# The first layer's own term inside adjacency blocks, and a reciprocal row spread by TensorE

## Chip, cores and metric

One Trainium2 chip, all 8 cores. Every core runs the same program on its own 2 of the 16 batch elements; the cores exchange nothing. The metric is the device time of the slowest core in microseconds (us). Five engines matter: PE (TensorE, matmuls), DVE (VectorE), ACT (ScalarE), POOL (GpSimd) and SP (SyncE, which issues DMAs). Each runs its own instructions in order and meets the others at semaphores.

## The reference

Four graph layers, each behind a layer norm and a relu, each added to x (16 x 512 nodes x 128 features), all over one 512 x 512 adjacency. Cut to what the change touches:

```python
def layer_0(x, A, ...):                       # attention, then a GIN step with an MLP
    h = x @ Wp + bp
    scores = leaky_relu(s_src[:, :, None] + s_dst[:, None, :], 0.2)
    attn = softmax(where(A <= 0, lowest, scores))
    h_gat = relu(layernorm((attn * A) @ h, gat_g, gat_b))
    h_agg = A @ h_gat
    h_gin = (1.0 + eps) * h_gat + h_agg        # the own term
    z = relu(layernorm(h_gin @ W1 + b1, mlp_g, mlp_b))
    return relu(z @ W2 + b2 + h_gat)
def layer_2(x, A, weight, bias):              # Chebyshev, K = 3
    d = sum(A, axis=-1) ** (-0.5)
    L = eye - d[:, None] * A * d[None, :]
    T2 = 2.0 * (L @ L) - eye
    return relu(sum_k(T_k @ x @ weight[k]) + bias)
h = relu(layernorm(x)); x = x + layer_0(h, A)
h = relu(layernorm(x)); x = x + layer_1(h)    # attention weights from the edge list
h = relu(layernorm(x)); x = x + layer_2(h, A)
h = relu(layernorm(x)); x = x + layer_3(h, A) # pair attention
```

## The kernel before

A core holds everything in SBUF. Nodes are cut into T = 4 tiles of P = 128; N = 512. Its 2 batch elements are called q = 0 and q = 1. A step of one batch element is written with its number, as `gin.0` or `gin.1`; a step without a number (such as `recip_row`) prepares something both share.

The order of every engine is a list written out by hand, `ORDER`, with one list each for "pool", "act", "dve" and "pe". `run(key, step, prepare)` walks the list and emits each entry. Nothing else orders the work. An engine that reaches an entry whose semaphore isn't up yet stands still, and all that is behind it in the list stands too. The PSUM banks are fixed: `bank_a`, `bank_b` and `bank_c` for each q, and `prep0` and `prep1` for the shared work.

The steps that the change and the prediction touch, in their order of time:

- Scores and attention. `scores_t` on DVE (L908) and ACT (L497), `exp_t` on ACT (L503), `weigh_t` (PE transposes at L1319, DVE multiplies by the adjacency at L925), `heads_t` on PE (L1326), `project` on PE. A filler of matmuls on ones (L1123) stands between them.
- Edge list for layer 1 (shared). DVE: `pick` and `pick_ends` (L687), `edge_args` (L699), `edge_max` (L704), `column_counts` (L814), later `number`, `one_hot`, `edge_scale`, `late_diag` (L801), `edge_low` (L805). PE: `edge_turn`, then `att_0` to `att_3` (L1220, L1222), read by ACT (L449) and DVE.
- End of attention. DVE: `heads_stats` (L837), `heads_join` (L846), `heads_gain` (L948), `heads_var` (L942, 128x4), `heads_root`, `heads_shift` (L961). ACT: `gat_out` (L507, L508) makes the f16 high part and the f32 value; POOL's `gat_low` (L379) makes the low part.
- `gin` on PE: h_gat times the adjacency, three passes over the 4 tiles in f16 (high times high, high times low, low times high) with 512 columns each at L1264, L1265 and L1275. The own term (1 + eps) h_gat comes as 12 extra matmuls of 128 columns against a scaled identity, `own_eye`, in two f16 parts (L1269, L1273).
- The adjacency's f16 parts: ACT's `adj_high0` and `adj_high1` (L420), POOL's `adj_low0` and `adj_low1` (L362).
- Degrees: ACT sums the rows (L429), DVE makes the roots and f16 parts, and PE spreads them over all partitions: `deg_row` (L1237) and `root_row` (L1246). ACT copies them out (L458). `recip_row` on DVE (L626) then takes the reciprocal of the whole 128x512 row. Its only reader is `lap` of layer 2 (L1016), some 20 us later.
- MLP: `mlp_in` on PE, `mlp_stats` and `mlp_join` on DVE, `f_root` on ACT (two instructions, L412 and L413) and then on DVE (L854, L857, L860), `mlp_shift` on DVE (L878), `mlp_apply` on ACT (L484), `mlp_turn` on PE (L1280) and ACT (L516), `mlp_base` on PE (L1352) and `mlp_out` on PE and DVE (L974).
- Layer 1 begins with DVE's `l1_stats` and ends its preparation with PE's `l1_turn` (L1280).
- Layer 2: `l2_out_a` and `l2_out_b` on DVE (L1024), `l2_self` on POOL (L391), `l1_bias` on POOL (L384) for layer 1's end.

```python
if own:
    for t in range(T):
        for part in range(2):
            pe.matmul(b[:, t * P:(t + 1) * P], h[:, 0, t], own_eye[:, part], start=False, stop=False)
```

Of the kernel before, what the change touches and what calls it, by code (L numbers as in the profile page):

```python
# [31 lines left out]
WARM_UP = (11, 6)  # L32
ATT_SHARED = 2
COUNT_TILES, DEGREE_TILES, EDGE_TILES, MASK_TILES, SCORE_TILES, EXP_TILES, WEIGH_TILES, HEAD_TILES = (
    tuple(f"{name}_{t}" for t in range(4))
    for name in ("counts", "degrees", "edges", "gat_mask", "scores", "exp", "weigh", "heads"))
# [16 lines left out]
        degrees_0 heads_root.0 degrees_1 degrees_2 degrees_3 degree_root gat_out.0 edge_exp heads_root.1
        gin.0 deg_row gat_out.1 f_root.0 root_row gin.1 edge_high mlp_apply.0 att_0 mlp_turn.0 f_root.1
        att_1 mlp_apply.1 att_2 m_root.0 mlp_turn.1 att_3 l1_apply.0 l1_high.0 att_own m_root.1 off.0
        l1_apply.1 l1_high.1 n_root.0 off.1 l2_apply.0 l2_high.0 l2_turn.0 n_root.1 u_high.0 l2_apply.1
        l2_high.1 l2_scale_a.0 l2_scale_b.0 l2_turn.1 p_root.0 u_high.1 l3_apply.0 l2_scale_a.1
# [4 lines left out]
        x_stats.0 own_share x_join.0 own_eye x_stats.1 s_root.0 x_join.1 x_apply.0 x_shift.0
        score_weights s_root.1 centre x_shift.1 x_apply.1 edges_0 pair_weights gat_mask_0 edges_1 biases
        gat_mask_1 edges_2 bias_low edges_3 gat_mask_2 scores_0.0 score_src.0 scores_1.0 gat_mask_3
        count16 scores_2.0 scores_3.0 row_starts negmax.0 row_ends pick negmax2.0 late_0 pick_ends
        scores_0.1 scores_1.1 score_src.1 scores_2.1 weigh_0.0 weigh_1.0 recip.0 scores_3.1 weigh_2.0
        edge_args negmax.1 late_1 recip2.0 negmax2.1 weigh_3.0 late_2 edge_max column_counts late_4
        heads_stats.0 weigh_0.1 heads_join.0 heads_gain.0 heads_var.0 weigh_1.1 weigh_2.1 heads_root.0
        weigh_3.1 heads_shift.0 edge_max2 recip.1 own_eye_low degrees edge_negmax degree_high
        degree_roots recip2.1 late_rows heads_stats.1 ordinal heads_join.1 degree_low heads_var.1  # L70
        heads_gain.1 root_high heads_root.1 root_low cap heads_shift.1 edge_sum number edge_sum2
        mlp_stats.0 edge_recip mlp_join.0 edge_recip2 late_share one_hot edge_scale late_w_high f_root.0
        late_w_low mlp_shift.0 late_none late_diag edge_low mlp_stats.1 mlp_join.1 recip_row f_root.1
        mlp_shift.1 mlp_out.0 l1_stats.0 l1_join.0 att_2 m_root.0 l1_shift.0 att_3 l1_apply.0 att_own
        mlp_out.1 l1_low.0 l1_stats.1 l1_join.1 own.0 m_root.1 l1_shift.1 l1_apply.1 l1_out.0 l1_low.1
        l2_stats.0 l2_join.0 own.1 n_root.0 l2_shift.0 l2_apply.0 l2_low.0 l1_out.1 l2_stats.1 l2_join.1
        lap.0 n_root.1 column_none l2_apply.1 late_mask u_low.0 l2_shift.1 l2_out_a.0 l2_low.1
        l3_stats_a.0 l2_out_b.0 lap.1 l3_stats_b.0 l3_join.0 p_root.0 l3_apply.0 u_low.1 pair_masks
        l3_shift.0 l2_out_a.1 l3_stats_a.1 l2_out_b.1 l3_stats_b.1 l3_join.1 pair_late2.0 p_root.1
        l3_shift.1 l3_apply.1 pair_mask_a.0 pair_max_a.0 pair_negmax_a.0 pair_mask_b.0 pair_max_b.0  # L80
        pair_negmax_b.0 pair_sum_a.0 pair_sum2_a.0 pair_recip_a.0 pair_mask_a.1 pair_late2.1
        pair_scale_a.0 pair_max_a.1 pair_sum_b.0 pair_negmax_a.1 pair_mask_b.1 pair_sum2_b.0
        pair_max_b.1 pair_recip_b.0 pair_sum_a.1 pair_negmax_b.1 pair_scale_b.0 pair_sum2_a.1
        pair_sum_b.1 pair_recip_a.1 pair_shares.0 pair_scale_a.1 late_feats.0 pair_sum2_b.1
        pair_recip_b.1 pair_shares.1 pair_scale_b.1 late_feats.1 late_low.0 l3_out_a.0 late_low.1
        l3_out_b.0 l3_out_a.1 l3_out_b.1""".split(),
    "pe": """
# [1429 lines left out]
```

## Time and profile before

| what | value |
|---|---|
| runs of the kernel | 103.47, 103.84, 114.08 us; median 103.84 |
| the profiled execution | 103.91 us |
| its span (slowest core, 6) | 102.2 us; all cores 100.3 to 102.2 us |
| PE busy | 93.0 us, 91% of the span |
| DVE busy | 83.6 us, 82% |
| ACT busy | 63.6 us, 62% |
| POOL busy | 18.4 us, 18% |

The span runs from the first instruction to the last of one core. The profiled execution took 1.7 us more than its span; that is what lies around it. The granted TensorE clock was full on core 6 all along. All times below are of core 6.

In a row of the timeline the first number is the start, the second how long it lasted from the first start to the last end. An instruction of an engine starts before the one ahead of it has ended, so what an instruction costs its engine is the distance to the next start, and not its length.

### The profile page before, as it was taken

What the parts mean: (1) busy time and instruction counts of PE and PEld (TensorE: products, weight loads), DVE (VectorE), ACT (ScalarE), POOL (GpSimd) and SP (SyncE); (2) the same over time, 40 slices, a digit from 0 to 9 for tenths busy, and PEclk for the clock granted to TensorE, in tenths of its full rate; (3) what the DMA queues carried; (4) which work ended last, traced back from release to release, by engine and by line L of the source; (5) the groups of instructions that cost most, each with busy time, mean ns of one, the idle gap of its engine ahead of it and who ended that gap; (6) DMA issues with size and microseconds to landing.
All of it is one profiled execution on the core that took longest, in us unless ns stands there. A gap on an engine that the chain in (4) does not pass through costs nothing.

```text
span 102.2 us, 2275 instructions; the slowest of 8 cores (100.3 to 102.2 us)
## 1 busy us (share of the span) xinstructions
PE 93.0 (91%) x755; PEld 70.7 (69%) x755; DVE 83.6 (82%) x372; ACT 63.6 (62%) x170; POOL 18.4 (18%) x33
## 2 busy tenths in 40 slices
PE   3999999999989999989599999999999969899950
PEld 1337786789879676677275675769959958689940
DVE  2396789999999999999999969589196957989960
ACT  3134699999997964779596454812742184689400
POOL 7700000493520404000222300040040000000000
PEclk9999999999999999999999999999999999999999
DMA  2989980000000000000000000000000000000033
GB/s 43 261 131 246 402 323 19 0 0 0 3 0 6 0 3 0 0 6 0 0 0 0 0 0 0 6 0 3 0 0 6 0 0 0 0 3 0 0 104 108
DMA packets 2179, 4.28 MB, mean 42 GB/s; under 512 B 372, under 2 KB 1016, under 8 KB 2040
## 3 DMA queue, kind: packets, MB, share of 16 engines
q1 hardware_dynamic: 1880, 4.00, 13.2%
q8 instruction: 6, 0.10, 0.5%
q10 hardware_dynamic: 288, 0.14, 0.4%
q14 instruction: 5, 0.04, 0.1%
HBM read 3.61 MB, written 0.52 MB: 40 GB/s over the span
## 4 chain that ended last, share of the span: by engine, by line
PE 58%; DVE 29%; ACT 6%; issue 4%; POOL 1%; DVEq 0%; POOLq 0%
PE bank L1123 10%; PE bank L1258 8%; PE bank L1326 4%; PE bank L1452 4%; PE bank L1319 3%; DVE recip_row L626 3%; PE bank L1280 3%; PE bank L1264 3%; PE bank L1275 3%; PE bank L1265 3%; DVE g_pt L884 2%; DVE s_t L961 2%; PE bank L1463 2%; PE bank L1292 2%; PE bank L1442 2%
## 5 line engine op out<-in xcount | busy, mean ns | idle before, releaser
L1123 PE MATMUL bank<-ones 128*128 128x512 f16 x33 | 10.7, 481 | 1.6 <-POOL eps_col L328 1.6
L1123 PEld LDWEIGHTS bank<-ones 128*128 128x128 f16 x33 | 3.8, 120 | 7.0 <-issue 4.2
L1326 PE MATMUL bank<-s_h,g_pt 128*128 128x128 f32 x64 | 7.7, 279 | 0.4 <-DVE g_pt L925 0.4
L1326 PEld LDWEIGHTS bank<-s_h,g_pt 128*128 128x128 f32 x64 | 7.3, 192 | 0.8 <-DVE g_pt L925 0.8
L362 POOL TENSOR_TENSOR adj_hl<-adj_t,adj_hl 128x1024 f16<-128x1024 f32 x2 | 4.3, 2143 | 17.4 <-ACT adj_hl L420 17.4
L1258 PEld LDWEIGHTS bank<-w,s_e 128*128 128x128 f32 x48 | 6.1, 192 | 1.1 <-issue 0.5
L1258 PE MATMUL bank<-w,s_e 128*128 128x128 f32 x48 | 6.6, 281 | 0.1
L1264 PE MATMUL bank<-adj_hl,s_e 128*128 128x512 f16 x16 | 6.1, 380 | 0.0
L1265 PE MATMUL bank<-adj_hl,s_e 128*128 128x512 f16 x16 | 6.1, 380 | 0.0
L503 ACT ACTIVATE s_e<-s_e,s_s 128x512 f32<-128x512 f32 x8 | 5.7, 712 | 0.0
L391 POOL TENSOR_TENSOR s_t<-s_e,deg_row 128x512 f32<-128x512 f32 x2 | 2.5, 1270 | 16.9 <-ACT s_e L531 16.9
L925 DVE TENSOR_TENSOR g_pt<-bank,adj_t 128x512 f32<-128x512 f32 x8 | 5.3, 684 | 0.2 <-PE bank L1319 0.2
L384 POOL TENSOR_TENSOR x_b<-x_all,rows 128x512 f32<-128x512 f32 x2 | 2.9, 1460 | 13.7 <-DVE x_all L974 13.7
L1024 DVE TENSOR_TENSOR x_all<-g_pt,x_all 128x256 f32<-128x256 f32 x4 | 2.5, 628 | 3.5 <-ACT g_pt L538 3.5
L908 DVE CUSTOM_DVE_ANT_0 s_t<-bank,gat_mask 128x512 f32<-128x512 f32 x8 | 5.3, 680 | 0.0
L497 ACT ACTIVATE s_e<-s_t,s_s 128x512 f32<-128x512 f32 x8 | 5.2, 714 | 0.0
L1280 PE MATMUL bank<-ident,g_pt 128*128 128x128 f32 x24 | 3.7, 276 | 0.7 <-DVE g_pt L884 0.7
L1452 PE MATMUL bank<-s_e,s_t 128*128 128x128 f32 x32 | 4.2, 280 | 0.0
L1319 PE MATMUL bank<-ident,s_e 128*128 128x128 f32 x32 | 4.2, 275 | 0.0
L1275 PE MATMUL bank<-adj_hl,s_e 128*128 128x512 f16 x16 | 4.1, 380 | 0.0
L379 POOL TENSOR_TENSOR s_e<-g_hg,s_e 128x512 f16<-128x512 f32 x2 | 2.3, 1157 | 9.4 <-ACT g_hg L508 9.4
L561 ACT ACTIVATE s_t<-s_t,p_s 128x256 f32<-128x256 f32 x8 | 3.9, 495 | 0.0
(316 smaller groups left out, 273.5 us busy)
## 6 DMA issues: line engine op xcount, KB each, us to landing
adj_n<-adj_rows SPq DMA_DIRECT2D x4, 256.0 KB, 8.2
adj_t<-adj_cols SPq DMA_DIRECT2D x1, 1024.0 KB, 8.9
w<-weights SPq DMA_DIRECT2D x1, 576.0 KB, 9.9
x_all<-x SPq DMA_DIRECT2D x2, 256.0 KB, 3.5
...
cols<-columns ACTq DMA_DIRECT2D x1, 4.0 KB, 3.5
```

Source lines behind the costliest of these rows:

```text
L503: act.activation(s_e[:, q, t], s_e[:, q, t], ACT.Exp, bias=s_s[:, q, 4, t:t + 1], accum_out=s_s[:, q, 5, t:t + 1]).then_inc(S["s_exp"], 1)
L908: dve.tensor_tensor_reduce(out=s_t[:, q, t], in0=bank_b[q][:], in1=gat_mask[:, t], scale=1.0, scalar=FLOAT_MIN, op0=ALU.add, op1=ALU.max, ...
L925: dve.tensor_tensor(g_pt[:, q, :, t * P:(t + 1) * P], tiled(weigh_bank[q][t][:]), adj_t[:, :, t * P:(t + 1) * P], ALU.mult).then_inc(S["g_ ...
L1123: pe.matmul(b[:], ones16[:], ones16[:].unsqueeze(1).broadcast_to([P, T, P]), start=True, stop=True)
L1258: ins = pe.matmul(b[:, c], f[:, c], m, start=(first and t == 0), stop=(last and t == T - 1))
L1264: pe.matmul(b[:], h[:, 0, t], m[:, 0, t], start=(t == 0), stop=False)
L1265: pe.matmul(b[:], h[:, 0, t], m[:, 1, t], start=False, stop=False)
L1275: ins = pe.matmul(b[:], h[:, 1, t], m[:, 0, t], start=False, stop=(t == T - 1))
L1280: ins = pe.transpose(b[:, t * P:(t + 1) * P], src[:, t], ident[:])
L1319: ins = pe.transpose(weigh_bank[q][t][:, j * P:(j + 1) * P], s_e[:, q, t, j * P:(j + 1) * P], ident[:])
L1326: ins = pe.matmul(bank_a[q][:, t * P:(t + 1) * P], g_pt[:, q, j, t * P:(t + 1) * P], s_h1[:, q, j], start=(j == 0), stop=(j == T - 1))
L1452: ins = pe.matmul(bank_b[q][:, c], p_e[:, q, j, c], p_g[:, q, j], start=False, stop=(j == T - 1 and t == TH - 1))
```

## The change

1. The own term goes into the adjacency's diagonal blocks. DVE makes `own_eye` once, in f32. POOL's new `own_sum` adds it to the four diagonal blocks (128x512), ACT's new `own_high` takes their f16 high part and POOL's new `own_low` the low part. `gin` reads the diagonal block of each tile from `adj_own` and the rest from `adj_hl`, so each 512 column matmul is cut into 2 or 3 pieces, and the 12 extra matmuls are gone.
2. The reciprocal row. DVE takes the reciprocal of the 128x4 degrees, makes two f16 parts of it, PE spreads them with 8 matmuls (`recip_row`) and ACT copies the result out. The 128x512 reciprocal on DVE is gone.
3. A new order of all four lists. `mlp_base.0` stands ahead of `gin.1`; `pair_masks` stands earlier on DVE, `l1_bias.1` behind `l2_self.0` on POOL, and the entries in front are in another order.

```diff
-                elif name == "recip_row":
-                    dve.wait_ge(S["deg_row"], 1)
-                    done(dve.reciprocal(recip_row[:], deg_row[:]), "recip_row")
+                elif name == "degree_recip":
+                    dve.wait_ge(S["deg_made"], T)
+                    done(dve.reciprocal(small[:, K_DREC], small[:, K_DEG]), "deg_recip")
+                elif name == "recip_high":
+                    after("deg_recip")
+                    done(dve.tensor_scalar(recip_hl[:, 0], small[:, K_DREC], SPLIT, None, ALU.mult), "recip_high")
+                elif name == "recip_low":
+                    after("recip_high")
+                    dve.scalar_tensor_tensor(out=recip_hl[:, 1], in0=small[:, K_DREC], scalar=SPLIT,
+                                             in1=recip_hl[:, 0], op0=ALU.mult, op1=ALU.subtract).then_inc(
+                        S["deg_parts"], 1)
...
-                    done(dve.tensor_scalar(own_eye[:, 0], ident[:], own_share[:], None, ALU.mult), "own_high")
-                elif name == "own_eye_low":
...
+                    dve.tensor_scalar(own_eye[:], ident[:], own_share[:], None, ALU.mult).then_inc(S["own_eye"], 1)
...
+                elif name == "own_sum":
+                    pool.wait_ge(S["own_eye"], 1)
+                    pool.wait_ge(S["adj_t_loaded"], 16)
+                    pool.tensor_tensor(own_sum[:], diag_blocks(adj_t), own_eye[:].unsqueeze(1).broadcast_to([P, T, P]),
+                                       ALU.add).then_inc(S["own_sum"], 1)
+                elif name == "own_low":
+                    pool.wait_ge(S["adj_high"], 3)
+                    pool.tensor_tensor(adj_own[:, 1], own_sum[:], adj_own[:, 0], ALU.subtract).then_inc(
+                        S["adj_low"], 1)
+                elif name == "own_high":
+                    act.wait_ge(S["own_sum"], 1)
+                    act.activation(adj_own[:, 0], own_sum[:], ACT.Copy).then_inc(S["adj_high"], 1)
...
+                elif name == "recip_row":
+                    act.wait_ge(S["row_spread"], ROW_COUNT[name])
+                    act.activation(recip_row[:], bank_c[1][:], ACT.Copy, scale=1.0 / SPLIT).then_inc(S["row_made"], 1)
...
+                elif name == "recip_row":
+                    pe.wait_ge(S["deg_parts"], 2)
+                    pe.wait_ge(S["row_made"], ROW_COUNT["root_row"])
+                    spread(bank_c[1], recip_hl).then_inc(S["row_spread"], 1)
...
+            def with_own(b, h, t, part, first=False, last=False):
+                for j0, j1 in ((0, t), (t, t + 1), (t + 1, T)):
+                    if j0 < j1:
+                        m = adj_own[:, part, t] if j0 == t else adj_hl[:, part, t, j0 * P:j1 * P]
+                        ins = pe.matmul(b[:, j0 * P:j1 * P], h, m, start=(first and j0 == 0),
+                                        stop=(last and j1 == T))
+                return ins
...
                 elif name == "mlp_in":
...
                     if q:
-                        pe.wait_ge(S["root_row"], 1)
+                        pe.wait_ge(S["row_made"], ROW_COUNT["recip_row"])
```

The order on DVE around the end of attention for q = 0, before. `pick_neg` and `edge_w` belong to the edge list, `g_` names to the heads:

```order
L704 ISA edge_w,small<-pick_neg,rows 128x128
L704 ISA small 128x1
L814 COPY cnt<-bank 128x8
L725 TENSOR_TENSOR small<-small 128x4
L837 BN_STATS g_stats<-bank 128x6 x4
L925 TENSOR_TENSOR g_pt<-bank,adj_t 128x4x128
L846 BN_AGGR g_mv<-g_stats 128x2 x4
L948 TENSOR_TENSOR g_y<-bank,rows 128x512
L942 TENSOR_TENSOR g_rstd<-g_mv,g_s 128x4
L925 TENSOR_TENSOR g_pt<-bank,adj_t 128x4x128 x2
```

The same place on DVE in the changed kernel, where its line numbers are other ones (L727 is `edge_max`, L710 `pick_ends`, L860 `heads_stats`, L948 `weigh`, L965 `heads_var`):

```order
L710 SCALAR_TENSOR_TENSOR pick_t<-krow,small,ge 128x128 x4
L748 TENSOR_TENSOR small<-small 128x4
L722 TENSOR_SCALAR pick_neg<-pick_t 128x512
L860 BN_STATS g_stats<-bank 128x6 x4
L971 TENSOR_TENSOR g_y<-bank,rows 128x512
L869 BN_AGGR g_mv<-g_stats 128x2 x4
L948 TENSOR_TENSOR g_pt<-bank,adj_t 128x4x128
L965 TENSOR_TENSOR g_rstd<-g_mv,g_s 128x4
L948 TENSOR_TENSOR g_pt<-bank,adj_t 128x4x128 x2
L727 ISA edge_w,small<-pick_neg,rows 128x128
L727 ISA small 128x1
```

`edge_max` stood ahead of the heads' statistics and now stands behind `weigh_2.1`; `pick_ends` came down into the place ahead of them.

PE behind `gin.1`, before (`ident,edge_w` is `edge_turn`, `s_e,ident` belongs to `mlp_base.0`):

```order
L1275 MATMUL bank<-adj_hl,s_e 128x512 x4
L1201 MATMUL bank<-ident,edge_w 128x128 x4
L1251 MATMUL bank<-bias_hl,bias_pick 128x512
L1352 MATMUL bank<-s_e,ident 128x512 x2
L1251 MATMUL bank<-bias_hl,bias_pick 128x512
L1258 MATMUL bank<-w,s_e 128x128 x4
```

The same place on PE in the changed kernel:

```order
L1308 MATMUL bank<-adj_own,s_e 128x128
L1156 MATMUL bank<-ident,recip_hl 128x128 x8
L1232 MATMUL bank<-ident,edge_w 128x128 x4
L1282 MATMUL bank<-bias_hl,bias_pick 128x512
L1289 MATMUL bank<-w,s_e 128x128 x4
```

`mlp_base.0` left this place for the one ahead of `gin.1`, and the spread of the reciprocals came in.

DVE around the MLP statistics of q = 1, before:

```order
L801 TENSOR_TENSOR late_dhl<-ident,late_w 128x512 x2
L805 TENSOR_TENSOR edge_wt<-bank,edge_wt 128x512
L837 BN_STATS f_stats<-bank 128x6 x4
L846 BN_AGGR f_mv<-f_stats 128x2 x4
L626 RECIPROCAL recip_row<-deg_row 128x512
L854 SCALAR_TENSOR_TENSOR f_rstd<-f_mv,f_rstd 128x4
L857 SCALAR_TENSOR_TENSOR f_rstd<-f_rstd 128x4
```

And in the changed kernel:

```order
L824 TENSOR_TENSOR late_dhl<-ident,late_w 128x512 x2
L828 TENSOR_TENSOR edge_wt<-bank,edge_wt 128x512
L860 BN_STATS f_stats<-bank 128x6 x4
L841 TENSOR_SCALAR late_neg<-cnt 128x4
L842 TENSOR_TENSOR cnt<-cnt 128x4
L869 BN_AGGR f_mv<-f_stats 128x2 x4
L877 SCALAR_TENSOR_TENSOR f_rstd<-f_mv,f_rstd 128x4
```

The long reciprocal between the statistics and `f_root.1` is gone, and two small instructions of `late_none` came in ahead.

## Rows read from the trace of the kernel before

**Rows 1.** Busy time by stretch, core 6: engine, busy us, (instructions), clock, DMA
```profile
13.90:29.10 15.20, 15.20 (x142) 12.96 (x141) 14.48 (x68) 15.20 (x35) 6.73 (x8) 1.00 0.08 27
33.50:44.70 11.20, 10.91 (x88) 7.20 (x86) 11.03 (x60) 8.15 (x25) 2.31 (x2) 1.00 0.00 1
44.70:54.30 9.60, 7.86 (x68) 5.70 (x69) 9.25 (x31) 7.55 (x19) 1.27 (x1) 1.00 0.01 2
54.30:83.10 28.80, 28.70 (x254) 21.98 (x254) 21.68 (x85) 13.21 (x33) 4.19 (x3) 1.00 0.01 1
```
**Rows 2.** The chain that ended last: start us, us, what
```profile
45.85 3.24 DVE recip_row L626
...
54.26 0.63 PE bank L1280 x4
```
**Rows 3.** Timeline of DVE: start us, us, instruction, [idle before it, and who ended it]
```profile
25.47 0.29 DVE L704 CUSTOM_DVE_ANT_0 edge_w<-pick_neg,rows 128x128 f32<-128x128 f32 x1
...
26.32 0.16 DVE L814 COPY cnt<-bank 128x8 f32<-128x8 f32 x1
26.39 0.16 DVE L725 TENSOR_TENSOR small<-small 128x4 f32<-128x4 f32 x1
26.79 0.89 DVE L837 BATCH_NORM_STATS2 g_stats<-bank 128x6 f32<-128x128 f32 x4 [0.24 <-PE bank L1326]
...
31.58 1.13 DVE L961 SCALAR_TENSOR_TENSOR s_t<-g_y,g_rstd,rows 128x128 f32<-128x128 f32 x4
...
32.79 0.32 DVE L653 SCALAR_TENSOR_TENSOR own_eye<-ident,own_share,own_eye 128x128 f16<-128x128 f32 x1
...
45.76 3.33 DVE L626 RECIPROCAL recip_row<-deg_row 128x512 f32<-128x512 f32 x1
49.00 0.10 DVE L854 SCALAR_TENSOR_TENSOR f_rstd<-f_mv,f_rstd 128x4 f32<-128x4 f32 x1
...
49.62 0.68 DVE L974 SCALAR_TENSOR_TENSOR x_all<-bank,x_all 128x512 f32<-128x512 f32 x1
```
**Rows 4.** Timeline of PE, the same columns
```profile
22.91 3.84 PE L1326 MATMUL bank<-s_h,g_pt 128*128 128x128 f32 x32
26.59 0.60 PE L1319 MATMUL bank<-ident,s_e 128*128 128x128 f32 x4
...
33.53 0.38 PE L1264 MATMUL bank<-adj_hl,s_e 128*128 128x512 f16 x1
...
36.79 0.61 PE L1237 MATMUL bank<-ident,deg_hl 128*128 128x128 f16 x8
37.23 0.39 PE L1246 MATMUL bank<-ident,root_cols 128*128 128x128 f16 x4
...
44.69 0.39 PE L1220 MATMUL bank<-edge_wt,one_hot 128*128 128x512 f16 x1 [0.27 <-DVE edge_wt L805]
```
**Rows 5.** Timeline of ACT, 45 to 50 us
```profile
45.34 1.08 ACT L449 ACTIVATE att_t<-bank 128x512 f16<-128x512 f32 x2 [0.65 <-PE bank L1222]
46.31 0.78 ACT L516 ACTIVATE s_e<-bank,cols 128x512 f32<-128x512 f32 x1
46.98 0.30 ACT L412 ACTIVATE f_rstd<-f_mv,eps_col 128x4 f32<-128x4 f32 x1
...
47.42 1.06 ACT L449 ACTIVATE att_t<-bank 128x512 f16<-128x512 f32 x2
49.74 1.50 ACT L484 ACTIVATE s_e<-bank,f_rstd 128x128 f32<-128x128 f32 x4 [1.25 <-DVE f_rstd L878]
```
**Rows 6.** Timeline of POOL: an instruction of the new ones' size
```profile
33.98 1.16 POOL L379 TENSOR_TENSOR s_e<-g_hg,s_e 128x512 f16<-128x512 f32 x1 [5.21 <-ACT g_hg L508]
```
**Rows 7.** Timelines of DVE and POOL, 74 to 77 us
```profile
74.27 0.42 DVE L1024 TENSOR_TENSOR x_all<-g_pt,x_all 128x256 f32<-128x256 f32 x1 [2.33 <-ACT g_pt L538]
...
75.61 1.25 DVE L1024 TENSOR_TENSOR x_all<-g_pt,x_all 128x256 f32<-128x256 f32 x1
...
75.32 1.27 POOL L391 TENSOR_TENSOR s_t<-s_e,deg_row 128x512 f32<-128x512 f32 x1 [7.81 <-ACT s_e L531]
```

More of the change, by code:

```diff
@@ L53 @@
[L53 to L57, printed above, removed]
@@ L58 @@
-        l2_scale_b.1 l3_turn.0 pair_cols.0 p_root.1 pair_rows_a.0 l3_apply.1 pair_rows_b.0 l3_turn.1
-        pair_exp_a.0 pair_rows_a.1 pair_rows_b.1 pair_cols.1 pair_exp_b.0 pair_exp_a.1 pair_exp_b.1
-        late_high.0 late_high.1""".split(),
-    "dve": """
[L62 to L86, printed above, removed]
@@ new lines @@
+        scores_0.0 project.0 scores_1.0 scores_2.0 scores_3.0 exp_0.0 exp_1.0 exp_2.0 exp_3.0 adj_high0
+        scores_0.1 scores_1.1 scores_2.1 project.1 scores_3.1 adj_high1 exp_0.1 exp_1.1 exp_2.1 own_high
+        exp_3.1 degrees_0 heads_root.0 degrees_1 degrees_2 degrees_3 degree_root gat_out.0 edge_exp
+        heads_root.1 gin.0 deg_row root_row gat_out.1 f_root.0 gin.1 recip_row edge_high mlp_apply.0
+        att_0 mlp_turn.0 f_root.1 att_1 mlp_apply.1 att_2 m_root.0 mlp_turn.1 att_3 l1_apply.0 l1_high.0
@@ new lines @@
+    "pe": """
+        fill_0 fill_1 centre score_weights warm_up x_turn.0 pair_weights fill_2 fill_3 score_rows.0
+        x_turn.1 score_cols.0 project.0 fill_late_0 edge_starts score_rows.1 fill_late_1 fill_late_2
+        score_cols.1 fill_late_3 weigh_0.0 weigh_1.0 project.1 weigh_2.0 weigh_3.0 heads_0.0 heads_1.0
+        heads_2.0 heads_3.0 picked weigh_0.1 weigh_1.1 weigh_2.1 heads_0.1 weigh_3.1 heads_1.1 heads_2.1
+        heads_3.1 gin.0 deg_row root_row mlp_in.0 mlp_base.0 gin.1 recip_row edge_turn mlp_in.1 att_0
+        mlp_turn.0 att_1 mlp_out.0 mlp_base.1 att_2 mlp_turn.1 att_3 mlp_out.1 l1_turn.0 own_spread
+        off.0 l1_base.0 l1_out.0 l1_turn.1 off.1 l1_base.1 l1_out.1 l2_turn.0 lap.0 u_base.0 u.0
+        l2_base.0 l2_out.0 l2_turn.1 lap.1 u_base.1 u.1 l2_base.1 l2_out.1 l3_turn.0 pair_rows.0
+        pair_cols.0 pair_feats.0 l3_turn.1 l3_self.0 pair_rows.1 pair_cols.1 pair_feats.1 l3_early_a.0
+        l3_self.1 l3_early_b.0 l3_early_a.1 l3_late.0 l3_early_b.1 l3_late_low.0 l3_late.1 l3_late_low.1""".split(),
@@ L1127, in _, with spread @@
             warm_up(WARM_UP[0])
+            def spread(b, parts):
+                for t in range(T):
+                    for part in range(2):
+                        ins = pe.matmul(b[:, t * P:(t + 1) * P], parts[:, part, t:t + 1].broadcast_to([P, P]),
+                                        ident16[:], start=(part == 0), stop=(part == 1))
+                return ins
             def column(c, n=1):
```

106 lines of the change are left out of this document (60 added, 46 removed).

## The prediction, made before the changed kernel ran

> **What bounds the kernel now.** I read the table of windows first, because busy shares over the whole span mix stages with different limits. It shows three kinds [rows 1]. From 33.5 to 44.7 us DVE is busy for 11.03 of 11.20 us and PE for 10.91, so both are full. From 44.7 to 54.3 DVE is still full (9.25 of 9.60) while PE has 1.74 us free. From 54.3 to 83.1 PE is busy 28.70 of 28.80 us and its list is the same in both kernels: nothing can be won there, and whatever is won or lost ahead of it is carried to the end. So the question is when PE starts `l1_turn.0`, at 54.26 before. The chain of waits [rows 2] has that start on it, and 8 us ahead of it one DVE instruction of 3.24 us, the 128x512 reciprocal. The timelines then show what stands around it: on DVE [rows 3] it lies between the statistics of `mlp_stats.1` and the refinement of `f_root.1`; on ACT [rows 5] an idle of 1.25 us ends at 49.74, when `mlp_apply.1` gets its scale from DVE.
>
> **The reciprocal.** Removing it frees 3.24 us of DVE, but not 3.24 us of time. What is late next is ACT's half of `f_root.1`. In the trace it started at 46.98, hidden under the reciprocal, and the next ACT instruction started at 47.42 [rows 5], so its result is there at about 47.5. It can't come earlier, since ACT stands in a fixed order: both copies of `att_0` (from 45.34, when PE had finished it), `mlp_turn.0` from 46.31, then `f_root.1`. DVE, free at 45.85, waits until 47.5: 1.7 us of the 3.24 become a wait. DVE's half took from 49.00 to 49.62 and some 0.1 us to land [rows 3], so the scale is ready at 48.25 in place of 49.7. On ACT two copies of `att_1` run from 47.42 for 0.97 us (as 45.34 to 46.31), so `mlp_apply.1` starts at 48.4 instead of 49.74 [rows 5]. Gain: 1.34 us. DVE's `mlp_out.0`, at 49.62 before [rows 3], stands right behind the scale in DVE's list. Its PE part isn't late, with 1.74 us idle in this stretch [rows 1], so it moves by the same 1.3 us, and `m_root.0` and `l1_turn.0` with it.
>
> **What makes the reciprocal instead.** Three DVE instructions of 128x4: one lets the next start after 0.07 us (26.32 to 26.39) [rows 3], 0.2 us in all. PE's 8 narrow matmuls cost 0.44 us, as `deg_row`'s 8 did from 36.79 to 37.23 [rows 4], and one ACT copy 0.49 us (half of 0.97) [rows 5]. PE's and ACT's parts lie between `gin.1` and `mlp_in.1`. Queued behind them on PE are `edge_turn` and `mlp_in.1`, on ACT `edge_high` and `mlp_apply.0`. Their cover is DVE's own queue: it reaches the statistics of `mlp_in.1` only after `late_diag` and `edge_low`, about 1 us after I have `mlp_in.1` done. If that cover is gone, it costs up to 0.5 us. I take nothing.
>
> **The own term on PE.** `gin.0` took from 33.53 to 36.79, 3.26 us [rows 4], for 24 matmuls with 12 x 512 + 12 x 128 = 7,680 columns. The new one has 30 matmuls (18 of 128 columns, 6 of 256, 6 of 384) and 6,144 columns. The narrow ones of `deg_row` cost 55 ns each (0.44 / 8), which is 0.43 ns a column with all overhead, so 6,144 columns are 2.63 us: 0.63 us less for each `gin`. I count none of it towards the end, as DVE and not PE sets when the MLP statistics run; it pays for the later start of `gin.0` below. At the bounds it is worth 2 x 0.63 = 1.3 us, or less than nothing if the cuts cost more than the narrow rows show. A rule stands against the cut: the Trainium skill (TensorE: Matmul & The Clock Gate, Back-to-back issue gap) gives about 81 ns for each 128 column matmul in a sustained stream of loads and matmuls. The trace has 55 ns for just such a stream. By the page's figure the 18 narrow pieces would cost 0.47 us more and, as an estimate from that page, `gin.0` would end that much later, with its statistics behind it; the sum here goes by the row.
>
> **POOL and ACT.** `own_sum` and `own_low` are 1.16 us each [rows 6]. `own_low` stands behind `adj_low1` and should be done near 30 us; `gin.0` needs it at about 34. POOL's idle hides both (5.21 us ahead of 33.98). If ACT's `own_high`, 0.49 us, put between `exp_2.1` and `exp_3.1`, were not hidden, it would delay the last transposes by that; DVE reads those only after `edge_max` and the root, over 1 us later. I take nothing; the bounds of this part are 0 and +0.5 us.
>
> **The new order.** This is the part that costs. Before, `edge_max` ran from 25.47 to 26.32, ahead of the heads' statistics at 26.79, which waited for PE (idle 0.24, released by PE) [rows 3]. Its 0.85 us lay in a time in which DVE had nothing urgent. Now it stands between `weigh_2.1` and `heads_root.0`, on the path to `heads_shift.0`. The statistics can't start much earlier in exchange: PE's `heads_3.0` ended at 26.59 [rows 4], PE is busy for all of the 15.20 us of that stretch [rows 1], and its instructions up to there are the same ones, regrouped; I give it 0.15 us. So `heads_shift.0` comes 0.7 us later (its start was 31.58). After it DVE's list is shorter by `own_eye`'s low part (0.3 us at 32.79) and by two small instructions of `late_none` that moved behind `edge_low` (0.14), and longer by the three small ones (0.2): 0.2 us net. So `edge_low`, on which PE's `att_0` waited at 44.69 [rows 4], comes 0.5 us later. `gin.0` starts 0.7 us late and ends 0.63 us sooner after that, at its old time. Bounds for the order: all hidden (0), or all exposed with no earlier start (+0.85 us).
>
> Other moves: `mlp_base.0` (3 matmuls of 512 columns, 0.66 us by the column price above) ahead of `gin.1` fills PE's wait for `gat_out.1`; `l1_bias.1` behind `l2_self.0` ends about when DVE's `lap.0` does; `pair_masks` left a place where PE was full anyway. I count each at nothing, with 0.3 us either way for the three.
>
> **The sum.** Reciprocal -1.34, order +0.5, the rest 0: -0.84 us, rounded -0.8. Against the profiled execution (103.91, of which 102.2 is span) this gives 103.1 us and a span of 101.4. The median of the runs shown is 103.84, the same to 0.1.
>
> **Rival 1: DVE stands behind POOL; slower.** Late in the trace a DVE instruction with two SBUF inputs ran into a POOL one. The `l2_out` instruction at 75.61 took 1.25 us where the same form at 74.27 took 0.42, and it ended 0.27 us after POOL's instruction of 75.32 was over (76.59) [rows 7]. So DVE stood still until POOL was done. The new POOL instructions run where DVE is full. `own_sum` starts right behind `own_eye`, and `late_1`, with two SBUF inputs, comes within 0.4 us of it; `own_low` runs at about 28.7 to 29.9, and `heads_var.0` (three SBUF tensors of 128x4) is due at 28.9. Each can be held for up to 1.16 us [rows 6]. The first is partly swallowed by DVE's idle ahead of the statistics (0.4 us by my count), so 0.7; the second costs 0.3 to 1.0. Together 1.3 us, so 103.1 + 1.3 = 104.4. It decides from 0.8 us on, where the gain is used up. Against it: no row shows a 128x4 instruction held, and `own_low` may miss `heads_var.0`. By the trace alone this is one case in one stretch. The Trainium skill (SBUF — State Buffer, SBUF: two separate sides) states the rule behind this: the port pair of VectorE and GpSimd is an exclusive lock, held for the whole instruction. Rows 7 agree. The rule knows no exception for small operands, and by it this rival would be what happens.
>
> **Rival 2: the order costs nothing.** If DVE's regrouped work in front is hidden (masks and edges fill its early waits) and part of `gin`'s 1.3 us counts, the gain is the full 1.34 us plus 0.3 to 0.6: 102.1 us. For it speaks that DVE had idle rows early on; against it, that PE is full there. The most that PE allows is its 1.74 us idle of 44.7 to 54.3, 0.29 of the stretch before [rows 1] and 1.26 of `gin`, less 0.44 for the spread: 2.85 us, 101.1.
>
> **Rival 3: the change takes nothing off the path.** The freed DVE time turns wholly into waits, for ACT's `f_root.1` and PE's `att_0`: 103.9 us. That asks for `att_0` 1.3 us late rather than 0.5.
>
> **How the numbers follow.** Forecast 0.42, Rival 1 0.25, Rival 2 0.24, Rival 3 0.09. A measurement of this kernel can tell about 2%, or 2.1 us, from no change: 101.8 and 105.9 are the marks. Half of Rival 2, in which `gin` counts as well, passes the lower one (0.12). A fifth of Rival 1, in which DVE is held at further places too, passes the upper one (0.05). The range reaches from Rival 2's better half to Rival 1 with both holds, 101.8 to 104.7.
>
> **What the changed kernel's profile would show.** Right: DVE idle of 1 to 2 us ahead of `f_root.1`, released by ACT; `gin` at 2.6 to 2.7 us; `heads_shift.0` starting near 32.3; `mlp_apply.1` near 48.9; `l1_turn.0` near 53.4. Rival 1: a 128x4 instruction of DVE far beyond 0.2 us while POOL is busy. Wrong: `heads_shift.0` at its old time or sooner, a `gin` over 3 us, or PE idle after 54 us.

## The result, and the profile after

The changed kernel takes 107.02 us (median of 4 runs, 106.67 to 107.68) against 104.00 for the kernel before on the same chip: ratio 1.0315 [1.024, 1.039], so slower. The 104.00 counts one run in a slow state (114.08 us), which the ratio leaves out; without it the median before is 103.84. Forecast was 103.1 us, with a range of 101.8 to 104.7. The profiled execution took 107.05 us, its slowest core (4) spans 105.2.

Here and below VectorE is DVE in the rows, TensorE PE, ScalarE ACT, GpSimd POOL. The first view is the page's row of TensorE's granted clock in 40 slices of the span, the second two stretches of core 4: the stretch, its length, then the busy us of PE, its weight loads, DVE, ACT and POOL, the granted clock, and DMA's share and GB/s, as in [rows 1].

```profile
PEclk9999999999985589999999999999999999999999
```
```profile
29.10:33.50 4.40, 1.93 (x9) 1.93 (x10) 4.30 (x23) 3.14 (x12) 0.57 (x1) 0.70 0.02 4
33.50:38.60 5.10, 5.10 (x29) 5.10 (x28) 2.69 (x15) 2.48 (x11) 1.00 (x1) 0.59 0.00 0
```

Before, no stretch of [rows 1] had a clock under 1.00. Now TensorE works for 1.93 of 4.40 us, and in the 5.10 us that follow it is never idle but has 0.59 of full speed, a mean near the lower of its two levels (1.2 of 2.4 GHz). The timelines of the same core tell what stands ahead of that. VectorE:

```profile
18.20 1.26 DVE L738 TENSOR_TENSOR small<-small 128x4 f32<-128x4 f32 x1
...
25.11 1.13 DVE L710 SCALAR_TENSOR_TENSOR pick_t<-krow,small,ge 128x128 f16<-128x128 f16 x4
26.16 2.10 DVE L748 TENSOR_TENSOR small<-small 128x4 f32<-128x4 f32 x1
...
28.52 0.88 DVE L860 BATCH_NORM_STATS2 g_stats<-bank 128x6 f32<-128x128 f32 x4
...
30.77 0.14 DVE L965 TENSOR_TENSOR g_rstd<-g_mv,g_s 128x4 f32<-128x4 f32 x1
...
34.60 0.69 DVE L948 TENSOR_TENSOR g_pt<-bank,adj_t 128x512 f32<-128x512 f32 x1 [0.98 <-PE bank L1353]
35.21 1.13 DVE L984 SCALAR_TENSOR_TENSOR s_t<-g_y,g_rstd,rows 128x128 f32<-128x128 f32 x4
```

GpSimd:

```profile
18.17 1.27 POOL L372 TENSOR_TENSOR own_sum<-adj_t,own_eye 128x512 f32<-128x512 f32 x1 [13.54 <-DVE own_eye L677]
...
25.88 2.35 POOL L366 TENSOR_TENSOR adj_hl<-adj_t,adj_hl 128x1024 f16<-128x1024 f32 x1 [1.88 <-ACT adj_hl L434]
28.52 1.16 POOL L376 TENSOR_TENSOR adj_own<-own_sum,adj_own 128x512 f16<-128x512 f32 x1 [0.28 <-ACT adj_own L447]
```

TensorE:

```profile
31.57 2.08 PE L1360 MATMUL bank<-s_h,g_pt 128*128 128x128 f32 x8 [2.79 <-DVE g_pt L948]
33.44 1.06 PE L1353 MATMUL bank<-ident,s_e 128*128 128x128 f32 x4
34.29 4.48 PE L1360 MATMUL bank<-s_h,g_pt 128*128 128x128 f32 x24
38.61 0.22 PE L1308 MATMUL bank<-adj_own,s_e 128*128 128x128 f16 x1
...
41.41 0.62 PE L1156 MATMUL bank<-ident,deg_hl 128*128 128x128 f16 x8
...
46.72 0.61 PE L1156 MATMUL bank<-ident,recip_hl 128*128 128x128 f16 x8
```

Two 128x4 instructions, with 0.16 us the usual length, are far too long. `late_1` (L738) starts at 18.20, just behind `own_sum`, and ends with it. `late_4` (L748) takes 2.10 us and ends at 28.26, as `adj_low1` does (25.88 + 2.35 = 28.23). So `heads_stats.0` starts at 28.52 instead of 26.79 [rows 3] and no longer waits for TensorE. TensorE now waits: 2.79 us ahead of `heads_0.1`, where it waited 0.39 in the kernel before:

```profile
29.85 1.38 PE L1326 MATMUL bank<-s_h,g_pt 128*128 128x128 f32 x10 [0.39 <-DVE g_pt L925]
```

Then comes the slow clock, and `heads_shift.0` starts at 35.21 instead of 31.58 [rows 3]. From there the plan works: the gin sum of graph 1 takes from 44.08 to 46.72, 2.64 us, where the old one took 3.26 [rows 4]. The end of the MLP:

```profile
52.02 0.31 ACT L426 ACTIVATE f_rstd<-f_mv,eps_col 128x4 f32<-128x4 f32 x1
...
52.59 0.16 DVE L877 SCALAR_TENSOR_TENSOR f_rstd<-f_mv,f_rstd 128x4 f32<-128x4 f32 x1 [1.70 <-ACT f_rstd L427]
...
53.42 0.81 ACT L504 ACTIVATE s_e<-bank,f_rstd 128x128 f32<-128x128 f32 x2
```

Where the 3.33 us reciprocal stood [rows 3], VectorE is idle 1.70 us and waits for ScalarE's half of `f_root.1`, as the forecast had it.

### The profile page after: what moved, and what is told of

Same layout as the page of the kernel before. It is cut to its first block, busy times and chain, and to the rows that moved or that the text cites. A ratio compares the mean times of both kernels' runs of the same rounds, so it can differ in the third digit from the quotient of the medians.

```text
span 105.2 us, 2322 instructions; the slowest of 8 cores (103.5 to 105.2 us)
## 1 busy us (share of the span) xinstructions
PE 95.2 (90%) x775; PEld 74.4 (71%) x775; DVE 83.2 (79%) x373; ACT 64.9 (62%) x172; POOL 20.6 (20%) x35
## 4 chain that ended last, share of the span: by engine, by line
PE 58%; DVE 23%; ACT 9%; issue 6%; POOL 1%; DVEq 0%; POOLq 0%
PE bank L1146 10%; PE bank L1289 9%; PE bank L1360 6%; PE bank L1299 3%; PE bank L1444 3%; PE bank L1314 3%; PE bank L1295 3%; PE bank L1353 2%; PE bank L1296 2%; ACT att_t L466 2%; PE bank L1503 2%; ACT s_t L581 2%; PE bank L1435 2%; PE bank L1326 2%; PE bank L1333 1%
## 5 line engine op out<-in xcount | busy, mean ns | idle before, releaser
L1360 PE MATMUL bank<-s_h,g_pt 128*128 128x128 f32 x64 | 10.4, 333 | 2.8 <-DVE g_pt L948 2.8
L1360 PEld LDWEIGHTS bank<-s_h,g_pt 128*128 128x128 f32 x64 | 9.9, 246 | 3.1 <-DVE g_pt L948 3.0
L948 DVE TENSOR_TENSOR g_pt<-bank,adj_t 128x512 f32<-128x512 f32 x8 | 5.2, 671 | 1.0 <-PE bank L1353 1.0
L563 ACT ACTIVATE s_e<-bank 128x512 f16<-128x512 f32 x2 | 1.2, 597 | 7.7 <-PE bank L1289 7.7
L1308 PE MATMUL bank<-adj_hl,s_e 128*128 128x384 f16 (+2 forms) x36 | 5.4, 272 | 0.0
L1308 PE MATMUL bank<-adj_own,s_e 128*128 128x128 f16 x24 | 4.9, 219 | 0.1
L1353 PEld LDWEIGHTS bank<-ident,s_e 128*128 128x128 f32 x32 | 4.1, 151 | 0.4
L1039 DVE TENSOR_TENSOR s_e<-bank,recip_row 128x512 f32<-128x512 f32 x2 | 1.4, 692 | 3.4 <-PE bank L1299 3.4
```

Of the source, the lines that this page charges most:

```text
L948: dve.tensor_tensor(g_pt[:, q, :, t * P:(t + 1) * P], tiled(weigh_bank[q][t][:]), adj_t[:, :, t * P:(t + 1) * P], ALU.mult).then_inc(S["g_ ...
L1308: ins = pe.matmul(b[:, j0 * P:j1 * P], h, m, start=(first and j0 == 0), stop=(last and j1 == T))
L1353: ins = pe.transpose(weigh_bank[q][t][:, j * P:(j + 1) * P], s_e[:, q, t, j * P:(j + 1) * P], ident[:])
L1360: ins = pe.matmul(bank_a[q][:, t * P:(t + 1) * P], g_pt[:, q, j, t * P:(t + 1) * P], s_h1[:, q, j], start=(j == 0), stop=(j == T - 1))
```

## The experiments

Ratios are to the kernel before, with a 95% interval. To compare whole kernels I cut each core's profile in three: the head (up to the start of `heads_stats.0`), the middle (from there to the end of VectorE's last instruction) and the end (from there to the end of the span). The table has medians over the eight cores of a profile, in us, worked out from the timelines; the last column is the measured time, which is that of the slowest core. The kernels are called e1 to e15 in the order in which they ran; "the third run" in an expectation is e3.

| kernel | head | middle | end | time |
|---|---|---|---|---|
| before | 26.34 | 72.12 | 2.61 | 103.9 |
| the change | 28.59 | 72.97 | 2.50 | 107.02 |
| e3, both holds avoided | 25.79 | 72.25 | 2.78 | 103.01 |
| e12, e3 with the wide reciprocal | 25.65 | 73.50 | 3.73 | 105.52 |
| e5, before + reciprocal part | 26.44 | 70.99 | 3.92 | 103.95 |
| e15, the same, one instruction less | 26.26 | 70.90 | 2.73 | 102.41 |
| e11, before + own term, no holds | 26.36 | 72.06 | 2.86 | 104.05 |
| e9, before + both parts, no holds | 26.48 | 70.82 | 2.72 | 102.48 |
| e13, before + 2 spare instructions | 26.40 | 72.13 | 3.77 | 104.49 |
| e14, before + 1 | 26.61 | 72.12 | 2.80 | 103.90 |

**Taking the holds away.** e1 lets `own_eye`, which starts `own_sum`, come behind `late_1`. e2 moves `late_4` and `edge_args` away from `adj_low1`. e3 does both.

```diff
e1, e3:
-  negmax2.0 pick own_eye late_0 late_1 scores_0.1
+  negmax2.0 pick late_0 late_1 own_eye scores_0.1
e2, e3:
-  pick_ends late_4 edge_args heads_stats.0 ... weigh_2.1 edge_max
+  pick_ends heads_stats.0 ... weigh_2.1 late_4 edge_args edge_max
```

> The changed kernel, with own_eye moved behind late_0 and late_1 on DVE, so that POOL's own_sum can't stand in the way of late_1 (128x4), which took 1.26 us there. Theory (a DVE instruction with two SBUF inputs is held while POOL runs): late_1 falls to about 0.16 us, DVE is 1.1 us earlier at 19 us; but late_4 is then held for longer by adj_low1 (whose start ACT sets), so that the heads' statistics stay near 28.5 us and the time near 107.0 (106.5 to 107.1). Rival (every microsecond of DVE in front counts in full): 105.9 or less.

105.74 us, 1.0177 [1.0102, 1.0253], so a miss: the rival came true. `late_1` takes 0.16 us, `late_4` still 2.10 on the slowest core. The move is worth 1.3 us, since what VectorE makes earlier also lets ScalarE and `adj_low1` start earlier. The cores differ here. On cores 0 and 2 `late_4` gets by, and `adj_low1` holds the next instruction, `pick_neg`, which has only one SBUF input (0.41 us in the change). Cores 5 and 6 are held at neither and are the shortest, 100.1 and 100.5 us. VectorE of core 0:

```profile
25.33 0.15 DVE L748 TENSOR_TENSOR small<-small 128x4 f32<-128x4 f32 x1
25.44 2.41 DVE L722 TENSOR_SCALAR pick_neg<-pick_t 128x512 f32<-128x512 f16 x1
```

> The changed kernel, with late_4 (128x4) and edge_args moved from ahead of heads_stats.0 to behind weigh_2.1 on DVE. Theory: the 2.10 us of late_4, held by POOL's adj_low1, go from DVE's path; heads_stats.0 starts at about 26.6 instead of 28.5 us, PE's idle ahead of heads_0.1 falls from 2.8 us to under 1, the granted clock stays full, and the time falls by 3 to 4.5 us to 102.5 to 104. Rival (the place of edge_max and the later order set the time, the hold costs only its own 2 us and the clock nothing): 105.0. Rival (holds only move: heads_var.0 or edge_args is held by own_low instead): 104 to 105.5, with such a record of over 0.5 us.

104.26 us, 1.0061 [1.0034, 1.0087]. `late_1` is still held (1.26), `late_4` no longer. The idle of TensorE shrinks to 1.57 us and the clock stays at full speed. But VectorE now reaches `heads_var.0` just behind the start of `own_low`, and the second hold that Rival 1 had named appears, on all eight cores, as the last rival of the expectation had it:

```profile
28.70 1.08 DVE L965 TENSOR_TENSOR g_rstd<-g_mv,g_s 128x4 f32<-128x4 f32 x1
```
```profile
28.60 1.16 POOL L376 TENSOR_TENSOR adj_own<-own_sum,adj_own 128x512 f16<-128x512 f32 x1 [0.28 <-ACT adj_own L447]
```

> Both moves of e1 and e2 in one. Theory: 102.5 to 103.5, as the sum of the prediction has it (103.1), if heads_var.0 is not held by own_low; if it is, by up to 0.9 us, 103.5 to 104.3. Rival (the new order itself is worse): 105 or more.

103.01 us, 0.9917 [0.9886, 0.9948]. VectorE of its slowest core:

```profile
18.31 0.16 DVE L738 TENSOR_TENSOR small<-small 128x4 f32<-128x4 f32 x1
...
26.43 0.89 DVE L860 BATCH_NORM_STATS2 g_stats<-bank 128x6 f32<-128x128 f32 x4 [0.43 <-PE bank L1360]
...
28.69 0.15 DVE L965 TENSOR_TENSOR g_rstd<-g_mv,g_s 128x4 f32<-128x4 f32 x1
...
32.61 1.13 DVE L984 SCALAR_TENSOR_TENSOR s_t<-g_y,g_rstd,rows 128x128 f32<-128x128 f32 x4
...
48.40 0.16 DVE L877 SCALAR_TENSOR_TENSOR f_rstd<-f_mv,f_rstd 128x4 f32<-128x4 f32 x1 [1.69 <-ACT f_rstd L427]
```

`heads_stats.0` waits for TensorE again, and `late_1`, `late_4` and `heads_var.0` are held on no core. The whole loss, 4.0 us, belongs to the two holds and to what hangs on them. The margin is thin: `heads_var.0` starts between 0.12 us ahead of `own_low` and 0.03 us behind it on the eight cores, and in e2 it started 0.08 to 0.10 us behind. On four cores `adj_low0` still holds another 128x4 instruction (L938), which takes 0.48 to 0.71 us there.

**Holds or clock.** e4 is the changed kernel with twelve matmuls of 128x512 that no one reads, in TensorE's wait ahead of `heads_0.1`. The holds stay.

```diff
-  weigh_2.1 heads_0.1
+  weigh_2.1 fill_wait heads_0.1
+  elif name == "fill_wait": warm_up(12, bank_b[0])
```

> The changed kernel, with 12 filler matmuls of 512 columns on ones (into a bank nobody needs then) on PE ahead of heads_0.1, where it sat idle for 2.8 us. Nothing else differs. Theory (the idle let the granted clock fall, and PE's heads of q = 1 ran at half speed, 24 of them in 4.3 us): the clock stays full, heads_1.1 to heads_3.1 take 2.8 us, and the time falls by 1.2 to 1.6 us, to 105.4 to 105.8. Rival (the clock fell for another reason, or its cost is hidden): 106.7 to 107.3 with the clock still low.

105.40 us, 1.0105 [1.005, 1.016]; `late_1` takes 1.26 and `late_4` 2.09 us as in the change, and the clock is full (core 2, the slowest):

```profile
33.50:38.60 5.10, 4.94 (x50) 4.52 (x49) 4.93 (x30) 3.52 (x15) 1.02 (x1) 1.00 0.00 0
```

So the clock costs 107.02 - 105.40 = 1.6 us, and the holds alone 105.40 - 103.01 = 2.4. As the four runs of e4 lie between 104.74 and 106.87, each of the two is good to about half a us.

The cores of the change bear this out, and show that the fall is not certain. All eight have the same idle of 2.79 to 2.80 us. Core 1 kept a mean granted clock of 1.00 and takes 74.6 us from `heads_stats.0` to the end of its span. Six cores have 0.978 to 0.984 and take 75.3 to 75.6 us, core 4, the slowest, has 0.968 and takes 76.7. In e4 this part takes 74.1 to 74.7 us.

**Each part on the order of before.** e5 is the kernel before with the reciprocal part alone, e6 with the own term alone, e8 with both.

```diff
e5, e8:
-  dve.reciprocal(recip_row[:], deg_row[:])
+  degree_recip, recip_high, recip_low (128x4) on VectorE;
+  recip_row on TensorE behind gin.1, its copy on ScalarE
e6, e8:
-  own_eye, own_eye_low as f16 parts, 12 matmuls of 128 columns
+  own_sum first on GpSimd, own_high behind exp_2.1, own_low behind adj_low1
```

> The kernel before, with the reciprocal part of the change alone: recip of the 128x4 degrees and its two f16 parts on VectorE, the row spread by TensorE behind gin.1, copied by ScalarE, and the 3.27 us RECIPROCAL of 128x512 gone; own term and all orders otherwise as before. Prediction's term: -1.34 us, so 102.6 us (102.2 to 103.0). Rival (what the removed stretch held comes from another wait, or the ScalarE copy ahead of edge_high and mlp_apply.0 delays the attention): 103.5 to 104. VectorE should be idle 1 to 2 us ahead of f_root.1, released by ACT.

103.95 us, 0.9997 [0.9972, 1.0021]: no gain, a miss. But its middle is 1.13 us shorter (table). The end is 1.3 us longer at the median core: 3.5 to 4.6 us on the eight cores, against 2.5 to 3.6 before.

> The kernel before, with the own-term part of the change alone, in the order of before: own_sum first on POOL, own_low behind adj_low1, own_high on ScalarE between exp_2.1 and exp_3.1; each gin sum's first piece near 2.63 us instead of 3.26. Prediction: nothing off the path but about 0.6 us for each gin, of which 0 to 0.6 counts: 103.4 to 104.0. With my theory of holds (a 128x4 VectorE instruction of two SBUF operands behind a POOL instruction) it depends only on where they fall: own_sum now runs early and delays adj_low0 and thereby nothing; if heads_var.0 (29.05 us) falls into own_low, 1.0 us longer: 104.5 to 105.0. Rival (TensorE load of the adjacency blocks is itself slower): gin above 2.8 us.

108.04 us, 1.0407 [1.0331, 1.0482]: a miss too, by 4 us. Its cores span from 101.0 to 106.0. The first timeline here is VectorE of core 1 (101.0), then GpSimd there; the other two are the same of core 4 (106.0).

```profile
17.11 0.16 DVE L930 SCALAR_TENSOR_TENSOR s_s<-s_s 128x4 f32<-128x4 f32 x1
17.25 1.14 DVE L698 SCALAR_TENSOR_TENSOR pick_t<-krow,small,ge 128x128 f16<-128x128 f16 x4
```
```profile
14.99 1.28 POOL L370 TENSOR_TENSOR own_sum<-adj_t,own_eye 128x512 f32<-128x512 f32 x1 [10.37 <-DMA adj_t<-adj_cols]
18.28 2.14 POOL L364 TENSOR_TENSOR adj_hl<-adj_t,adj_hl 128x1024 f16<-128x1024 f32 x1 [2.02 <-ACT adj_hl L432]
```
```profile
17.89 1.26 DVE L930 SCALAR_TENSOR_TENSOR s_s<-s_s 128x4 f32<-128x4 f32 x1
19.15 3.62 DVE L698 SCALAR_TENSOR_TENSOR pick_t<-krow,small,ge 128x128 f16<-128x128 f16 x4
```
```profile
17.86 1.27 POOL L370 TENSOR_TENSOR own_sum<-adj_t,own_eye 128x512 f32<-128x512 f32 x1 [13.24 <-DMA adj_t<-adj_cols]
19.09 2.14 POOL L364 TENSOR_TENSOR adj_hl<-adj_t,adj_hl 128x1024 f16<-128x1024 f32 x1
```

`own_sum` starts when the adjacency matrix lands, which differs by 3 us from core to core. On core 1 it is over before VectorE comes to its small instructions. On core 4 it holds one of them for 1.26 us, so that `pick_ends` comes late and runs into `adj_low0`, another 2.5 us. One hold led to the next, and the slowest core sets the time. On five cores, core 1 among them, `heads_var.0` is held by `own_low` as well and takes 0.86 to 1.03 us.

> The kernel before with both parts of the change (the reciprocal by TensorE and ScalarE, the own term in blocks of its own), in the order of before. If the parts add and no 128x4 instruction is held: 102.0 to 102.6. If heads_var.0 is held by own_low: 103.0 to 103.6. Rival (own term and reciprocal are worth nothing without the new order): 103.8 or above.

106.33 us, 1.0242 [1.0187, 1.0297], more than the 103.6 us that the expectation allowed for a hold, by the same chain of two holds; the first falls on the 128x128 f16 comparisons of `pick` here (four, 0.74 us together), which took up to 1.79. Cores that were not held at `pick_ends` span 99.3 to 101.3, the others 103.5 to 104.5. `heads_var.0` takes 0.85 to 0.88 us on six cores.

**The same parts with GpSimd's work moved.** e9 is e8, e11 is e6, each with this change alone:

```diff
-  own_sum adj_low0 layer_weights adj_low1 own_low gat_low.0 gat_low.1
+  adj_low0 own_sum adj_low1 own_low gat_low.0 gat_low.1 layer_weights
+  own_low waits for heads_var.0 (g_var), layer_weights for edge_low (e_low)
```

> The eighth run's kernel (both parts on the order of before, 106.33 us), with POOL's instructions moved only: own_sum behind adj_low0 instead of ahead of it, own_low held back until heads_var.0 is done, layer_weights behind gat_low.1 and edge_low. Theory of holds: the 128x128 f16 instructions of VectorE (ge 1.77 us instead of 0.74, pick_ends 3.6 instead of 1.13) and heads_var.0 (1.0) return to their lengths on every core; the time from heads_stats.0 to the end, 73.9 us on the eighth run's cores that were not held at pick_ends, becomes 72.9; total 101.3 to 102.3. Rival (the long instructions had another cause, or POOL's moved instructions hold others): 103 or above.

102.48 us, 0.9865 [0.9817, 0.9912], with cores from 99.2 to 100.3. All these instructions are back at their lengths; what is still held is `l2_out`, as in the kernel before [rows 7], and nothing else by more than 0.15 us. e9 is faster than both kernels, by 1.3% against the one before.

> The sixth run's kernel (own term alone on the order of before, 108.04 us), with POOL's instructions moved as in the ninth. Theory of holds: the whole 4 us were holds and what they made of the clock, so 103.0 to 103.8, at or just under before (103.9), the gin sums worth 0 to 0.9 us. Rival (the own term in blocks costs something itself): 104.5 or above.

104.05 us, 1.0021 [0.9989, 1.0052], just above what was expected. The 4 us of e6 were holds and what hung on them, and the own term is worth nothing by itself: `gin` is shorter, but nothing behind it comes earlier.

e10 takes e9's spread and copy of the reciprocal row out of the way, behind `mlp_in.1` and `mlp_apply.0`.

> The ninth run's kernel with the spread of the reciprocal behind mlp_in.1 and into bank_b[1], and its copy by ScalarE behind mlp_apply.0, where ScalarE was idle 0.65 us in the trace of before. Theory for the fifth run's 104.0 (reciprocal alone gained nothing because spread and copy stood ahead of edge_turn, edge_high and mlp_in.1 and delayed the attention by 1.0 us): att_0 0.4 to 1 us earlier, total 0.5 to 1 us under the ninth run's. Rival (these stages had slack, the limit is TensorE's sum of work behind them): the same within 0.2 us.

102.53 us, 0.9871 [0.9829, 0.9913], the same as e9, so the rival came true. My first idea for e5, that spread and copy delay the attention, falls; those stages had slack.

**What the reciprocal and the order are worth on the changed order.** e12 is e3 with the wide reciprocal back and the spread and copy gone; the three small instructions on VectorE stay in it, unused. e7 is e3 with `edge_args` and `edge_max` ahead of `heads_stats.0` again, and `pick_ends` further forward, ahead of `own_eye`.

> The third run's kernel (103.0 us) with the 128x512 RECIPROCAL back on VectorE ahead of f_root.1, and the spread and copy of the row gone from TensorE and ScalarE. By the prediction's term (1.34 us): 104.3 (104.0 to 104.6). Rival (as the fifth run had it, the reciprocal part is worth nothing): 103.0 to 103.3. If own_low and own_sum matter with it, between the two.

105.52 us, 1.0165 [1.0116, 1.0213], 2.5 us above e3, twice the expected 1.3. The middle accounts for 1.25 of it and the end for 0.95: the same long end as in e5.

> The third run's kernel (both holds avoided, 103.0 us), with pick_ends, edge_args and edge_max back ahead of heads_stats.0 and late_4 alone behind weigh_2.1. Theory of the prediction: edge_max behind weigh_2.1 cost 0.5 us and is worth it here: heads_shift.0 0.4 to 0.9 us earlier, total 102.3 to 102.7. Rival (the work moves ahead of heads_stats.0, which then waits for it, so the order is worth nothing): 102.9 to 103.2. Rival of the hold theory: edge_args or edge_max (two SBUF operands) fall into adj_low1 and take over 1.5 us more: 104 or above.

107.61 us, 1.0333 [1.0264, 1.0402]. This doesn't measure what I wanted; the third expectation came true, and the first `edge_max` instruction, 0.28 us for its like, is held by `adj_low1`:

```profile
26.39 2.11 DVE L727 CUSTOM_DVE_ANT_0 edge_w<-pick_neg,rows 128x128 f32<-128x128 f32 x1
```
```profile
26.17 2.18 POOL L366 TENSOR_TENSOR adj_hl<-adj_t,adj_hl 128x1024 f16<-128x1024 f32 x1 [0.52 <-ACT adj_hl L434]
```

What the order is worth is read from e3 and e9 instead, which have both parts and none of the long holds: 103.01 - 102.48 = 0.53 us for the old one. They differ in GpSimd's order too, so this is the price of all lists together.

**The long end.** e5 and e12 have two instructions more on VectorE than the kernel before, counting the waits that stand as instructions of their own (431 to 429); the other kernels up to e12 have at most one more. e13 and e14 are the kernel before with two and one spare 128x1 memsets on VectorE at the start. e15 is e5 with `recip_low` left out and the high part spread twice and halved, so its reciprocal lacks the low half.

```diff
e13, e14:
+  dve.memset(spare[:, 0:1], 0.0)
+  dve.memset(spare[:, 1:2], 0.0)        (e13 alone)
```

> The kernel before with two 128x1 memsets more on VectorE at the start, where it waits for data. Theory (with two instructions more, the last ones of VectorE's program lie in another instruction transfer, which the end of the program waits for): 105.0 to 105.4, the stretch from VectorE's last instruction to the end 3.5 to 4 us instead of 2.6. Rival (the long end belongs to what the reciprocal part does, or to chance): 103.9.

104.49 us, 1.0073 [1.0044, 1.0101]: half of the rise that was expected. The end takes 3.77 us, as expected.

> The kernel before with one 128x1 memset more on VectorE. Theory (border between one and two more): 103.9, the end stretch 2.6 us. Rival (each instruction more costs something of its own at the end): 104.4 or above.

103.90 us, 1.001 [0.9984, 1.0035]; the end takes 2.80 us.

> The fifth run's kernel (reciprocal alone, 103.95 us) without recip_low, the high part spread twice and halved, so that the low half of the reciprocal is left out and VectorE has one instruction more than before instead of two; TensorE's and ScalarE's work is the same. Theory: the end stretch falls back to 2.6 us and the gain of the reciprocal comes through: 102.6 to 103.0. Rival: 103.9 as the fifth run.

102.41 us, 0.988 [0.9828, 0.9931]; the end takes 2.73 us, and the gain of the reciprocal comes through. Below is what the DMA engines of core 0 moved from 94 to 106 us, in 40 slices of 0.3 us, for e5, e13 and e14 in this order.

```profile
GB/s 0 55 0 0 0 0 0 297 140 0 259 219 341 205 283 3 14 10 3 0 0 0 0 0 0 0 0 0 0 0 0 0 0 0 0 0 0 0 0 0
```
```profile
GB/s 0 0 0 0 0 0 0 0 0 0 0 198 239 0 160 273 297 205 341 34 0 0 17 10 0 0 0 0 0 0 0 0 0 0 0 0 0 0 0 0
```
```profile
GB/s 0 0 0 0 0 0 0 0 55 0 0 0 0 72 341 24 55 324 229 266 294 144 0 0 0 0 0 0 0 0 27 0 0 0 0 0 0 0 0 0
```

The large numbers are the output. The small ones behind them are an instruction transfer of 0.01 MB on queue q14. In e14 it comes near 103 us, when the span is over (102.0). In e5 it comes at 98.5 to 99.7 us and the span ends at 100.4; in e13 at 100.6 to 101.2, and the span ends at 101.9. So it is on all cores: in e5, e12 and e13 the last transfer of q14 comes ahead of the span's end on all eight, in the kernel before, the change and the other runs behind it on all eight. That two spare instructions lengthen the end is shown by e13 and e14; that the program's end waits for this transfer is read from its place alone. e13's end grew by 1.2 us at the median core and its time by 0.6. The slowest core of the kernel before (6) had an end of 3.30 us already, and the slowest of e13 (7) has 3.82.

## Why the prediction was wrong

- **The reciprocal, -1.34 us.** Right in mechanism and near in size: the wait of 1.70 us (1.7 worked out), and a middle that is 1.13 (e5), 1.22 (e15) and 1.25 us (e12 against e3) shorter. Its three small instructions, costed at 0.2 us, were also two instructions net, and alone on the old order they cost 1.3 us at the end. In the change, with one net, they don't.
- **What makes it instead, 0.** Right (e10 against e9).
- **The own term on TensorE, counted at 0, with 2.63 us for a `gin`.** Right: 2.64 us, and e11 shows the nothing. The narrow pieces cost what the row of 55 ns says. By the Trainium skill's 81 ns (TensorE: Matmul & The Clock Gate, Back-to-back issue gap) it would, as an estimate, have been 3.1 us; the trace does not agree.
- **POOL and ACT: "I take nothing; the bounds of this part are 0 and +0.5 us."** This step failed, together with the step of the new order. I had asked whether the new GpSimd instructions are done in time, and kept what they do to VectorE for Rival 1. In place of 0 the runs show 4.0 us for this collision: 2.4 for the two holds (e4 against e3) and 1.6 for the clock behind them (the change against e4).
- **The new order, +0.5.** As a price of the list the number was right (0.53, e3 against e9), but not its parts: in the table the head of e3 is 0.69 us shorter than that of e9, where I gave 0.15, and its middle 1.43 longer, so two larger effects nearly cancel. What the step lacked is the collision: I followed `edge_max`, but not `late_4`, which the new order puts beside `adj_low1`, a GpSimd instruction that was there before. In the trace of before `late_4` starts at 26.39 [rows 3], 0.23 us ahead of `adj_low1`, and this POOL row I had not weighed:

```profile
26.62 2.15 POOL L362 TENSOR_TENSOR adj_hl<-adj_t,adj_hl 128x1024 f16<-128x1024 f32 x1 [2.82 <-ACT adj_hl L420]
```

- **The sum.** Without holds 103.01 came out against 103.1. Part of this agreement is luck: at the median core e3 gains some 0.3 us and not 0.8, and the rest is that its cores lie closer together (100.7 to 101.4, before 100.3 to 102.2).
- **Rival 1.** The right mechanism at one right place (`late_1`, 1.26 us) and one that didn't fire (`heads_var.0` came at 30.77, when `own_low` was over; in e2 it took 1.08). It was priced at 1.3 us, got 0.25, and its list held the new instructions of GpSimd alone. The Trainium skill (SBUF — State Buffer, SBUF: two separate sides) says that a VectorE instruction in a two-port mode, or with two SBUF inputs where GpSimd's reads SBUF, and a GpSimd one exclude each other, and that whichever starts first keeps the port pair for its whole length. Every hold of these runs agrees: 1.26, 2.10, 1.08, 2.11 us, each ending 0.02 to 0.15 us behind GpSimd's instruction. "No row shows a 128x4 instruction held" was no evidence: in the whole trace of before no 128x4 instruction with two SBUF inputs started while a GpSimd instruction ran.
- **The clock.** No step had it. A hold was counted at its own length, less VectorE's slack. Here the two made TensorE idle for 2.79 us, its clock went to the lower level on seven of the eight cores, and that added 1.6 us.
